# An adaLN block with a masked projection and a quantised gated MLP on one core: the maxima of the bounds over the partitions formed by TensorE, the second gate's vector summed in row slices during the product phase, statistics and normalisation kept apart

**Profiler page.** One profiled execution on the slowest core, in us unless ns is written; L12 is line 12 of the kernel. 1 busy time (PEld: TensorE's weight loads), 2 busy tenths in 40 slices (PEclk: granted clock), 3 DMA queues, 4 the chain that ended last, 5 costly groups with the idle time before them and its releaser, 6 DMA issues.

```text
span 1190.4 us, 13015 instructions
## 1 busy us (share of the span) xinstructions
PE 1129.2 (95%) x4770; PEld 534.9 (45%) x4770; DVE 656.8 (55%) x838; ACT 397.6 (33%) x718; POOL 335.4 (28%) x349
## 2 busy tenths in 40 slices
PE   5698986997999999999999999999999999999998
PEld 2544533553554444444444444444444444444444
DVE  4887828787667576666666666664442222222222
ACT  0321105544546354445454454543330000000000
POOL 1022315544664243344334533341110000000000
PEclk9798997998999999999999999999999999999999
DMA  9984231332443334444454545321536434334320
GB/s 363 415 299 142 71 106 36 89 98 62 150 150 143 89 115 121 148 144 150 142 152 136 143 142 145 121 80 45 217 123 222 148 110 148 121 136 148 110 101 35
DMA packets 89663, 167.08 MB, mean 140 GB/s; under 512 B 18496, under 2 KB 53056, under 8 KB 86912
## 3 DMA queue, kind: packets, MB, share of 16 engines
q1 hardware_dynamic: 78096, 125.88, 32.8%
q0 software_dynamic: 11504, 40.38, 9.3%
HBM read 117.47 MB, written 48.76 MB: 140 GB/s over the span
## 4 chain that ended last, share of the span: by engine, by line
PE 76%; DVE 12%; issue 4%; POOL 3%; ACT 2%; DMA 2%; DVEq 1%; SPq 1%; POOLq 0%; ACTq 0%
PE pA L1053 28%; PE pB L1053 13%; PE pA L1149 12%; PE pB L1149 11%; PE pA L947 7%; DVE work L1266 4%; DMA work<-in_L_wmod 2%; PE pB L936 1%; ACT work L727 1%; DVE work L1192 1%; DVE small L1167 1%; DVEq L1168 1%; DVE work L1180 1%; POOL small L590 1%; DVE work L1204 1%
## 5 line engine op out<-in xcount | busy, mean ns | idle before, releaser
L1053 PE MATMUL pA<-work 128*128 128x512 f16 x1680 | 378.5, 380 | 5.7 <-ACT work L848 2.9
L1053 PEld LDWEIGHTS pA<-work 128*128 128x128 f16 x1680 | 164.5, 98 | 205.5 <-ACT work L848 3.9
L947 PE MATMUL pA<-work 128*128 128x512 f32 x512 | 233.2, 613 | 2.7 <-ACT work L751 1.4
L1053 PE MATMUL pB<-work 128*128 128x512 f16 x752 | 176.2, 379 | 0.0
L947 PEld LDWEIGHTS pA<-work 128*128 128x128 f32 x512 | 99.4, 198 | 121.4 <-issue 117.3
L1149 PE MATMUL pA<-work 128*128 128x512 f16 x672 | 147.7, 379 | 0.0
L848 ACT ACTIVATE work<-pA 128x512 f32<-128x512 f32 x126 | 75.2, 597 | 208.8 <-PE pA L1053 208.6
L673 POOL DMA_DIRECT2D h_scratch<-work x84 | 64.4, 766 | 283.6 <-DVE work L1419 283.4
L1149 PE MATMUL pB<-work 128*128 128x512 f16 x630 | 138.4, 379 | 0.0
L1419 DVE SCALAR_TENSOR_TENSOR work<-work 128x512 f16<-128x512 f16 x84 | 67.6, 805 | 115.8 <-ACT work L854 115.8
L727 ACT ACTIVATE work<-pB,small 128x128 f32<-128x128 f32 x256 | 92.2, 474 | 114.3 <-PE pB L936 85.1
(11 more groups left out here) (122 smaller groups left out, 968.4 us busy)
## 6 DMA issues: line engine op xcount, KB each, us to landing
work<-in_L_wmod SPq DMA_DIRECT2D x12, 2048.0 KB, 15.0
work<-h_scratch SPq DMA_DIRECT2D x16, 1376.0 KB, 6.1
h_scratch<-work POOLq DMA_DIRECT2D x84, 256.0 KB, 2.9
work<-in_L_ffn_gate_w SPq DMA_DIRECT2D x84, 128.0 KB, 3.1
work<-in_L_ffn_up_w SPq DMA_DIRECT2D x84, 128.0 KB, 3.2
work<-in_L_ffn_down_w SPq DMA_DIRECT2D x96, 112.0 KB, 2.4
work<-in_L_attn_data SPq DMA_DIRECT2D x16, 512.0 KB, 4.4
x_scratch<-work POOLq DMA_DIRECT2D x16, 512.0 KB, 5.8
```

Of the source, the lines that this page charges most:

```text
L947: last = pe.matmul(pA[:, 2 * par(t) + h, :], hT1[par(t)][:, c, :], wT[:, c, h * H:(h + 1) * H], start=(c == 0), stop=(c == KT - 1))
L1053: last = pe.matmul(ps, w[:, m, c], bc[b][:, mv_, s, c], start=begin, stop=(i == n - 1 and c == KT // 2 - 1 and s == 1), skip_group_check=True)
```

**Timings so far.**

| what | value |
|---|---|
| time, median of 3 | 1191.95 us (1191.89 to 1193.1) |
| profiled execution: time, span | 1192.35 us, 1190.4 us |
| TensorE matmul busy | 1129.2 us, 95% |
| VectorE busy | 656.8 us, 55% |
| ScalarE busy | 397.6 us, 33% |
| GpSimd busy | 335.4 us, 28% |
| mean granted clock of TensorE | 0.974 of full speed |

**Task.**

```python
mod = (silu(c) @ wmod).reshape(1, 6, 1, -1)          # wmod: 1024 x 6144
sa, ca, ga, sb, cb, gb = mod[:, 0], ..., mod[:, 5]
ga = (2 * (ga >= 0) - 1) * maximum(abs(ga), 0.25)    # gb in the same way
h = layernorm(x) * (1 + ca) + sa
x = x + ga * (h @ (weight * block_mask).T + bias)
h = layernorm(x) * (1 + cb) + sb
gate = h @ (gate_w * gate_s).T
up   = h @ (up_w * up_s).T
x = x + gb * ((silu(gate) * up) @ (down_w * down_s).T)
```

**Modification.**

1. The four bounds' maxima over the partitions: in tile 5's first half of `attend`, after 3 of 8 matmuls, TensorE transposes `bmx` (128 x 4 to 4 x 128); VectorE reduces the 4 rows and puts the results on the diagonal of a 4 x 4 matrix; after three more matmuls TensorE spreads it over 128 partitions with a matmul by ones; VectorE copies it to `bma`. `partition_all_reduce` is gone.
2. The vector for `gb` is summed in the product phase: pieces 10 and 11 and their `sum_half` are gone. Eight row slices of `wmod` (128 x 1024, 512 KB each) go through two buffers, one slice per group from g = 4 on, each added by one VectorE instruction at the end of the group. The row sum on TensorE moves from group 2 to group 13, the clamp from g = 3 to g = 14.
3. For the first layernorm VectorE's statistics (`stats1`) and normalisation (`normalise(0, ...)`) stand apart, with other work between them, where they followed one another; GpSimd's `rstd_of(0, ...)` moves accordingly.
4. The turned weight goes through four PSUM banks in the first half of its turns instead of two; `transpose(0, 1)` comes after the mask's first total.
5. In the product phase `hi_part(15)` and `lo_part(15)` come later in group 2, group 0's weight turn comes at its end, and the pair sums of the third weight block come ahead of the other work of t = 15.

```diff
@@ -147,6 +147,9 @@
         gb_sign = at(O_HF, 4 * D)
         down_s_row = at(O_HF + 4 * D, 4 * D)
+        gb_slice = [tb, gb_sign]
+
+        SLICE_GROUP = 4
@@ -170,7 +173,7 @@
         mst = [b_[:, D * k:D * (k + 1)].bitcast(I32) for b_ in (late, unit16[4]) for k in range(4)]
         wst = [mid[:, D * k:D * (k + 1)] for k in range(4)] + [ga, gab] + [at(o + 4 * D * k, 4 * D) for k in range(2)]
-        mp = [unit16[k] for k in (0, 1, 2, 3, 0, 1, 2, 3, 4, 0, 1)] + [at(O_WC, 4 * PIECE)]
+        mp = [unit16[k] for k in (0, 1, 2, 3, 0, 1, 2, 3, 4, 0)]
         o = O_GA + 2 * 4 * D
@@ -210,6 +213,8 @@
         bmx = cols(4)
         bma = cols(4)
+        bdiag = cols(4)
+        brow = cols(1)
         b1, g1, p1, s1, i1, b2, u2, p2, s2, i2 = (cols(1) for _ in range(10))
@@ -217,10 +222,14 @@
         colp = pB[:, 2, 0:2 * KT]
         colp2 = pA[:, 3, 0:2 * KT]
+        boundT, boundp = pA[:, 3, P:2 * P], pA[:, 3, 3 * P:3 * P + 4]
         sump = [pB[:, 3, 4 * NB * g:4 * NB * (g + 1)] for g in range(2)]
         rowsum = [pA[:, 0, :], pA[:, 2, :]]
-        turned = [pA[:, 1, :], pA[:, 3, :]]
+        turned = [pA[:, 1, :], pA[:, 3, :], pA[:, 0, :], pA[:, 2, :]]
+
+        def turned_at(u):
+            return turned[u % 4 if u < KT else u % 2]
         rowp = [pB[:, 2:4, :].rearrange("p h n -> p (h n)"), pB[:, 2:4, :].rearrange("p h n -> p (h n)")]
@@ -234,13 +243,18 @@
         bias_loaded = sem("bias_loaded")
         down_s_loaded = sem("down_s_loaded")
-        piece_loaded = [sem(f"piece_loaded{m}") for m in range(12)]
+        piece_loaded = [sem(f"piece_loaded{m}") for m in range(10)]
         row_summed = sem("row_summed")
...
         acc_used = sem("acc_used")
         cols2_copied = sem("cols2_copied")
+        slice_loaded = [sem(f"slice_loaded{k}") for k in range(2)]
+        slice_summed = sem("slice_summed")
+        bounds_turned = sem("bounds_turned")
+        bounds_max = sem("bounds_max")
+        bma_copied = sem("bma_copied")
         m_loaded = [sem(f"m_loaded{r}") for r in range(KT)]
@@ -311,7 +325,7 @@
-        SUMMED = [1, 3, 4, 5, 6, 7, 8, 9, 10, 11]
+        SUMMED = [1, 3, 4, 5, 6, 7, 8, 9]
@@ -345,6 +359,11 @@
                 turned_in[k].append(len(UNITS))
                 UNITS.append(("dn", v // FC, v % FC) if v < NDN - 1 else ("dnl", 0, 0))
+
+        slices_at = {}
+        for k in range(KT):
+            first = min(us[0] for g, us in turned_in.items() if us and g >= SLICE_GROUP + k - 1)
+            slices_at.setdefault(first, []).append(k)
         NUNIT = len(UNITS)
@@ -416,10 +435,8 @@
                 elif m == 8:
                     sp.wait_ge(mask_summed, KT)
-                elif m in (9, 10):
-                    wait_summed(sp, m - 5)
-                elif m == 11:
-                    wait_summed(sp, 8)
+                elif m == 9:
+                    wait_summed(sp, 4)
                 dst = mp[m].rearrange("p (t n) -> p t n", t=KT)
@@ -479,10 +496,8 @@
                     sp.wait_ge(xg_ready, t + 2)
                     load_x(t + 3)
-                if t == 2:
-                    load_piece(10)
-                if t == 5:
-                    load_piece(11)
+                if t == 8:
+                    wait_summed(sp, 8)
                 if 8 <= t < 8 + EARLY:
@@ -497,6 +512,10 @@
             sp.dma_start(down_s_row, down_s.rearrange("n o -> o n").to_broadcast([P, D])).then_inc(down_s_loaded, 16)
             for u in range(EARLY + 2, NUNIT):
+                for k in slices_at.get(u, []):
+                    if k >= 2:
+                        sp.wait_ge(slice_summed, k - 1)
+                    sp.dma_start(gb_slice[k % 2], mod_v[:, k, 5 * D:6 * D]).then_inc(slice_loaded[k % 2], 16)
                 load_unit(u)
@@ -635,13 +654,13 @@
             rstd_of(0, 2)
+            rstd_of(0, 3)
             for t in range(NT + 1):
-                if t == 5:
-                    pool.wait_ge(bounds_in, 4)
-                    pool.partition_all_reduce(bma, bmx, P, bass.bass_isa.ReduceOp.max).then_inc(bounds_out, 1)
-                if 3 <= t <= LAST - 2:
+                if 6 <= t <= LAST - 2:
                     rstd_of(0, t + 2)
+                if t == 15:
+                    pair_sums(2)
                 if t in (12, 14):
@@ -661,10 +680,10 @@
                 if t <= LAST:
                     pool.dma_start(x1_d[t], x1_of(t)).then_inc(x1_late_stored if 2 <= t < 6 else x1_stored[par(t)], 16)
-                if t in (0, 1):
+                if t in (1, 2, 3, 4):
                     rstd_of(0, t + 3)
-                if t in (12, 14, 15):
-                    pair_sums((12, 14, 15).index(t))
+                if t in (12, 14):
+                    pair_sums((12, 14).index(t))
@@ -749,7 +768,7 @@
                 act.wait_ge(w_turned, n + 1)
                 act.activation(wT[:, 4 * half:4 * half + 4, P * r:P * (r + 1)],
-                               turned[half].rearrange("p (c n) -> p c n", n=P), ACT.Copy).then_inc(wT_ready, 1)
+                               turned_at(n).rearrange("p (c n) -> p c n", n=P), ACT.Copy).then_inc(wT_ready, 1)
@@ -763,8 +782,6 @@
                 dst = combos_of(r)
                 hf0, hf1 = hf_of(r)
-                if r == 2:
-                    wait_summed(act, 10)
                 if r == 8:
@@ -787,8 +804,6 @@
                 act.wait_ge(unit_turned, u + 1)
                 if kind == "gu":
-                    if c == 0 and g == 0:
-                        wait_summed(act, 11)
                     if c == NWC - 1 and g == 0:
@@ -887,8 +902,6 @@
                     if g == 0:
                         hi_part(LAST - 2)
-                    if g == 2:
-                        hi_part(LAST)
                 if g:
@@ -901,6 +914,8 @@
                     take(snap2, run_bank[k]).then_inc(snap2_ready, 1)
                     silu_of(g, 0)
+                    if g == 2:
+                        hi_part(LAST)
                 if g:
@@ -963,8 +978,11 @@
             def gate_row(v, dst):
-                for h in range(2):
-                    wait_summed(pe, 2 * v + h)
+                if v == 5:
+                    pe.wait_ge(slice_summed, KT)
+                else:
+                    for h in range(2):
+                        wait_summed(pe, 2 * v + h)
                 for h in range(2):
@@ -990,11 +1008,12 @@
                 pe.wait_ge(w_masked[r], 1)
                 for half in range(2):
-                    if n:
-                        pe.wait_ge(wT_ready, 2 * n + half - 1)
+                    u = 2 * n + half
+                    if u >= 4:
+                        pe.wait_ge(wT_ready, u - 3 if u < KT else u - 1)
                     for c in range(4):
                         d = 4 * half + c
-                        last = pe.transpose(turned[half][:, P * c:P * (c + 1)], wst[r][:, P * d:P * (d + 1)], ident)
+                        last = pe.transpose(turned_at(u)[:, P * c:P * (c + 1)], wst[r][:, P * d:P * (d + 1)], ident)
                     last.then_inc(w_turned, 1)
@@ -1004,8 +1023,8 @@
             columns(0, colp[:, 0:KT])
             columns(1, colp[:, KT:2 * KT])
+            mask_total_of(0)
             transpose(0, 1)
-            mask_total_of(0)
             for n in range(4):
@@ -1024,7 +1043,17 @@
             for t in range(2, NT + 1):
-                if t <= LAST:
+                if t == 5:
+
+                    attend(t, 0, range(0, 3))
+                    pe.wait_ge(bounds_in, 4)
+                    pe.transpose(boundT[0:4, :], bmx, ident).then_inc(bounds_turned, 1)
+                    attend(t, 0, range(3, 6))
+                    pe.wait_ge(bounds_max, 2)
+                    pe.matmul(boundp, one[0:4].to_broadcast([4, P]), bdiag[0:4], start=True, stop=True)\
+                      .then_inc(bounds_out, 1)
+                    attend(t, 0, range(6, KT))
+                elif t <= LAST:
                     attend(t, 0)
@@ -1033,7 +1062,7 @@
                     transpose(1, MID[t])
                 if t == 5:
-                    pe.wait_ge(cols2_copied, 1)
+                    pe.wait_ge(bma_copied, 1)
                 if t <= LAST:
@@ -1105,7 +1134,7 @@
                 pe.wait_ge(gate1_ready, g + 1)
                 product(one_bank[k], b, w, [(A22, T4)], True, p4_done)
-                if g == 2:
+                if g == SLICE_GROUP + KT + 1:
                     pe.wait_ge(hf_ready, NT)
@@ -1323,8 +1352,16 @@
                 bound_of(1, s_b)
+            def maxima():
+                dve.wait_ge(bounds_turned, 1)
+                dve.tensor_reduce(brow[0:4], boundT[0:4, :], AXX, ALU.max).then_inc(bounds_max, 1)
+                dve.wait_ge(bounds_max, 1)
+                dve.tensor_scalar(bdiag[0:4], ident[0:4, 0:4], brow[0:4], None, ALU.mult).then_inc(bounds_max, 1)
+
             def scales():
                 dve.wait_ge(bounds_out, 1)
+                dve.tensor_copy(bma, boundp).then_inc(bma_copied, 1)
+                dve.wait_ge(bma_copied, 1)
@@ -1347,6 +1384,15 @@
```

(50 more changed lines are left out.)

**Outcome.** The edit saved 1.8% of the run time.

| what | before | after |
|---|---|---|
| time, median of 4 | 1192.53 us | 1171.51 us (1171.19 to 1171.64) |
| ratio to before | 1 | 0.9821, 95% interval 0.9804 to 0.9838 |
| span of the profiled execution | 1190.4 us | 1169.6 us |
| attention, from `attend(1, 1)` to the first product | 271.9 us | 240.6 us |
| of it, TensorE idle in named waits | 28.9 us | 7.2 us |

The change took 21.0 us off. The lengths of the phases are read from TensorE's timeline (before: 82.95, 354.90 and 889.95 us as the starts of the three phases; after: 82.29, 322.90 and 869.23 us), and their idle time is the sum of the waits that the timeline shows in them. The attention phase became 31.3 us shorter, and the product phase gave 11.2 us of that back.

The account below looks back on a forecast made before the run. TensorE, 95% busy, bounds the time through its idle time and slow clock. Savings of 13, 4, 5 and 4 us less 1 and 3 us added were summed as -22 to -24 us: 1169 us, range 1159 to 1181.

Parts of the forecast that it names:

- That TensorE's dry spells in the attention phase set the time: Whole kernel: TensorE, 95% busy, bounds the time, so its idle time and slow clock count; it stops behind the bounds.
- What the reduction cost: Attention phase: VectorE idles 20.4 us until GpSimd's reduction and the small operation behind it end; scales could be ready at about 165 us.
- The waits of the bounds and of the sum: Attention phase: 13 us off the 15.1 us idle from 172.4 to 201.5 us, and 4 us off further waits up to 300 us.
- the 4 us taken from the later waits: Further TensorE waits up to 300 us, caused mostly by the second half of the gate's sum: 4 us off.
- The clock: Attention phase: warm matmuls in place of cold ones, 16 in 8.8 us against 32 in 13.9 us, give about 5 us.
- The small terms: Statistics apart, four banks and group 2's order give about 4 us; added: 1 us for transpose and tiny matmul, 3 us new waits.
- the new waits: Attention tiles 6 to 10: some new waits as VectorE and ScalarE become the limit, adding 3 us.
- That TensorE would not see the slices: Product phase: eight slice sums of about 1.5 us, in 24 us groups with VectorE two thirds busy, shouldn't be seen by TensorE.
- the way to the other side: Product phase: VectorE stalls on slices or late banks, holding TensorE some 3 us in eight groups; attention recovers only 20 us: 1196 us.
- That the new order at the start of the product phase would gain: Product phase, group 2: its order, together with statistics kept apart and four banks, gives about 4 us.

**Why the prediction came out right, and which of its steps did not.**

The main cause of the 21.0 us is that TensorE no longer runs dry in the attention phase: its idle time there fell from 28.9 to 7.2 us, and with the slow stretches behind those waits the phase shrank from 271.9 to 240.6 us. Part of that, 11.2 us, was given back in the product phase. The forecast of 1169 us (1159 to 1181) met the measured 1171.5 us, and in part by luck: its terms add up to 22 us, nearly all of it in the attention phase, and to nothing in the product phase. The attention phase gave more than that, 31.3 us, and the product phase took 11.2 us back, and these two misses nearly cancelled.

**That TensorE's dry spells in the attention phase set the time: right.** The runs share the 31.3 us out roughly. The maxima moved to TensorE alone shortened the phase by 11.8 us. The second gate's sum moved into the product phase alone shortened it by 14.5 us. Putting the first layernorm's statistics and normalisation back together in the changed kernel, with the old order of VectorE and GpSimd for the tiles up to 7, cost it 6.7 us. The three make 33.0 us, close to the whole of 31.3 us.

**What the reduction cost: right in size, not in its cause.** The prediction put the waits behind the bounds down to GpSimd's reduction together with the small operation behind it, without looking at what lay between the two. In the trace before, 18 us passed from GpSimd's last step ahead of the reduction to its first behind it. Only the first 11 us of these were the reduction; another 7.3 us passed before GpSimd did its next instruction. That one belonged to tile 7's reciprocal deviation (one over the standard deviation, which the normalisation needs), and VectorE stood still for it for 20.4 us, with the calculation of the scales behind it in program order. With that one step moved ahead of the reduction and nothing else changed, the kernel took 1184.7 us, a ratio of 0.9925. Moving the maxima to TensorE, alone, gave 0.9914. And in the changed kernel, where that step is ahead anyway, putting the reduction back on GpSimd cost nothing: ratio 0.9780 against 0.9821. So the work on TensorE isn't needed for the gain; it added a wait of 1.05 us in each of the four kernels that have it, and the stretch of matmuls around it took 9.0 to 10.4 us, against 8.5 to 9.5 us in the four without. The Trainium skill, "GPSIMD Engine Reference", section "Instruction dispatch", says that the first call of a freshly loaded kernel on GpSimd pays a load of about 6 us that shows as no instruction. The traces agree in kind, with a longer time: 7.2 to 10.7 us stand ahead of the 0.39 us of the reduction, charged to no wait.

**The waits of the bounds and of the sum: right, in size too.** The prediction took 17 us of waits off for the two together. With the maxima moved alone TensorE's idle time in the attention phase fell by 7.4 us, with the sum moved alone by 9.5 us. In the latter run the wait of 5.6 us near 283 us and the one of 6.3 us near 200 us went, and one of 2.2 us came near 211 us. (The list of waits from 172.4 to 300 us that the prediction added up to 21.3 us has one more row, 1.3 us, so the whole is 22.6 us; the 4 us taken from the later waits don't hang on it.)

**The clock: right in sign, half the size.** 5 us were forecast for warm in place of cold matmuls. The attention phase lost 31.3 us, of which 21.7 us were waits; the other 9.6 us are for the most part matmuls and transposes that ran slowly after a wait. Sixteen matmul records took 8.77 and 8.87 us behind two of the old waits and 7.03 us in the changed kernel; eight transposes took 1.97 us and 1.04 us. From 201.5 to 240 us and from 240 to 300 us the mean granted clock was 0.95 and 0.94 before and 1.00 after, that is, the changed kernel stayed on the level of 2.4 GHz, and the kernel before fell to that of 1.2 GHz after its waits. The Trainium skill, "TensorE: Matmul & The Clock Gate", section "The HAM clock gate", tells of just these two levels, set by how busy the engine has been; by that rule, the trace agrees.

**The small terms: the statistics too small, the new waits too large.** The prediction gave 4 us to the statistics kept apart, the four banks and the new order together; the statistics with their order alone were worth 6.7 us, 3.1 us of it waits. It added 3 us of new waits in the tiles from 6 on; TensorE waited 1.7 us there, once.

**That TensorE would not see the slices: wrong, and the largest miss.** The prediction weighed 1.5 us of VectorE per slice against groups of 24 us with VectorE busy two thirds. A group of 56 matmuls takes 12.1 us, half of that, which leaves VectorE about 4 us in each. The conclusion held even so for the sums themselves: they took 1.2 to 2.2 us, and when nothing else was late they held nobody. What it didn't look at is where the slices' loads stand. They go through the queue of SyncE ahead of the group's weight units, and each waits for the slice sum before it. In one group the units' loads went out at 397.9 us though their buffers were free at 393.0 us; VectorE waited 9.9 us for such loads between 400 and 560 us, and TensorE waited for VectorE and ScalarE (1.7, 0.7, 2.4, 0.7 us and less). The prediction had named such a stall as the way to the other side, with 3 us in each of eight groups; it came, but with 5.7 us in all. With the same slices summed in the same groups, but issued behind the units, the product phase was 6.8 us shorter, and the kernel took 1164.0 us, a ratio of 0.9747.

**That the new order at the start of the product phase would gain: wrong by the trace.** TensorE waited 3.3 us in group 0 and 3.7 us ahead of group 3, against 2.8 and 2.5 us before, and its first 32 matmul records behind the wait in group 0 took 8.8 us, where the 32 ahead of it took 7.1 us. The first wait comes as GpSimd forms the third block's pair sums (4.7 us, up to 323.9 us) ahead of tile 13's sums, whose end at 330.2 us releases ScalarE's next steps:

```profile
319.21 1.15 POOL L649 TENSOR_TENSOR work<-work 128x512 f16<-128x512 f16 x1
...
328.92 1.27 POOL L644 TENSOR_TENSOR work<-work 128x512 f32<-128x512 f32 x1
...
330.21 1.06 ACT L799 ACTIVATE work<-work 128x1024 f16<-128x1024 f32 x1 [4.71 <-POOL work L644]
```

The second ends when the low part of tile 15 does, at 367.1 us, which group 3 waits for; it was moved later, and the row sum on TensorE that stood in that place before had gone to group 13. The slices alone, in the old order, lengthened the product phase by 6.1 us, so some 5 us of the 11.2 us came with the other parts of the change. That order wasn't tried by itself, so these readings rest on the traces alone. The four PSUM banks for the turned weight show no clear gain: TensorE waited 1.6 us there for ScalarE's copies, against 1.0 us before, and the start-up ended at 82.3 us, against 83.0 us; they weren't tried by themselves either.

**What to carry to other kernels.**

Before moving an operation off a slow engine, look at what stands behind it in that engine's program order: here one small step of another tile, queued behind the reduction, was worth nearly as much as the move, and one line took it ahead. When work is moved into a phase with slack, check its loads as well as its arithmetic: a load that waits for a result, placed ahead of others in a queue, makes them all wait, and it belongs behind what doesn't depend on it. And when an engine's waits go, count the slow matmuls behind each wait too: here they were worth nearly half as much again as the waits themselves (9.6 us beside 21.7 us).

**What was new about the hardware.**

A `partition_all_reduce` of 128 x 4 values shows as 0.39 us on GpSimd, but 7.2 to 10.7 us pass without a wait before it (7.2, 7.6, 10.5 and 10.7 us in four kernels). The two long ones are those of the two kernels that load 2 MB of `wmod` at the same time (the 16 DMA engines were busy throughout from 159 to 165 us), the two short ones those of the kernels without that load; whether the load is the cause was not tried. GpSimd's next instruction came 7.3 us (7.7 us in another kernel) after the end of the reduction though it had nothing to wait for. These stretches are seen only as idle time charged to issue. In the two kernels where the step for tile 7 stands ahead of the reduction, GpSimd's next instruction waited for VectorE until 7.8 us after the reduction in any case, so a pause there could cost nothing.
